# Causal masks of the single diagonal score pieces: from TensorE's accumulation to a table that VectorE adds while it takes the maximum

**Profiler page.** One profiled execution on the slowest core, in us unless ns is written; L12 is line 12 of the kernel. 1 busy time (PEld: TensorE's weight loads), 2 busy tenths in 40 slices (PEclk: granted clock), 3 DMA queues, 4 the chain that ended last, 5 costly groups with the idle time before them and its releaser, 6 DMA issues. The chain is left out here.

```text
span 837.7 us, 16430 instructions
## 1 busy us (share of the span) xinstructions
PE 754.6 (90%) x5261; PEld 451.0 (54%) x5261; DVE 576.6 (69%) x1083; ACT 417.4 (50%) x586; POOL 152.6 (18%) x247
## 2 busy tenths in 40 slices
PE   2899999999968989989989889889989889889898
PEld 2688888888844444444444444444444444433686
DVE  1666666566567678778788777788688778751475
ACT  2213333333330556656566656656556566578332
POOL 3002112212230111211211212202112212211220
PEclk9899999999975699999999999999999999999899
DMA  9403233224739225625616625517517427000244
GB/s 293 160 26 118 96 102 125 88 90 130 163 91 197 66 34 65 97 34 64 89 30 72 80 39 72 76 31 84 72 24 95 62 36 96 3 2 1 88 163 150
DMA packets 44738, 71.24 MB, mean 85 GB/s; under 512 B 10372, under 2 KB 27988, under 8 KB 44652
## 3 DMA queue, kind: packets, MB, share of 16 engines
q1 hardware_dynamic: 44636, 67.60, 41.7%
q0 software_dynamic: 64, 3.15, 0.9%
HBM read 47.46 MB, written 24.12 MB: 85 GB/s over the span
## 5 line engine op out<-in xcount | busy, mean ns | idle before, releaser
L1125 DVE TENSOR_REDUCE top<-psum 128x1 f32<-128x512 f32 (+3 forms) x608 | 370.0, 657 | 93.2 <-PE psum L989 57.1
L938 ACT ACTIVATE prob<-psum 128x1024 f32<-128x1024 f32 (+1 forms) x256 | 244.8, 971 | 178.9 <-PE psum L1011 177.8
L989 PE MATMUL psum<-kT,qT 60*128 60x512 f32 (+3 forms) x768 | 200.2, 416 | 33.8 <-DVE top L1125 29.4
L1028 PE MATMUL psum<-prob,vq 128*32 128x512 f32 (+3 forms) x1536 | 169.0, 512 | 4.9 <-ACT oT L917 3.7
L1011 PE MATMUL psum<-qT,kT 63*128 63x512 f32 (+3 forms) x768 | 151.5, 411 | 12.1 <-ACT prob L938 9.7
L895 POOL TENSOR_SCALAR_AFFINE_SELECT prob<-prob 128x512 f32<-128x512 f32 x128 | 80.5, 634 | 440.5 <-ACT prob L938 213.2
L989 PEld LDWEIGHTS psum<-kT,qT 60*128 60x128 f32 x768 | 105.8, 196 | 94.0 <-DVE top L1125 73.7
L1011 PEld LDWEIGHTS psum<-qT,kT 63*128 63x128 f32 x768 | 73.3, 192 | 136.7 <-ACT prob L938 91.9
L975 PE MATMUL psum<-mask_k,mask_q 64*128 64x128 bf16 (+1 forms) x704 | 96.3, 275 | 6.7 <-DVE top L1125 4.6
L302 POOL TENSOR_TENSOR part<-full,part 128x512 fp32r<-128x512 f32 x32 | 41.2, 1289 | 190.8 <-ACT part L298 190.6
L615 PE MATMUL psum<-wt_hi,xT_hi 128*128 128x512 f32 x256 | 73.1, 407 | 1.3 <-DVE wt_lo L698 1.3
(11 more groups left out here) (89 smaller groups left out, 568.2 us busy)
## 6 DMA issues: line engine op xcount, KB each, us to landing
kT<-k_scratch SPq DMA_DIRECT2D x96, 128.0 KB
qT<-q_scratch SPq DMA_DIRECT2D x96, 128.0 KB
q_scratch<-part SPq DMA_DIRECT2D x32, 256.0 KB, 2.2
k_scratch<-part SPq DMA_DIRECT2D x32, 256.0 KB, 2.2
xt<-_attn_hidden_states_dram SPq DMA_DIRECT2D x16, 256.0 KB, 2.7
xc<-_attn_hidden_states_dram SPq DMA_DIRECT2D x16, 256.0 KB, 2.7
out_dram<-y SPq DMA_DIRECT2D x16, 256.0 KB, 2.0
kT<-alibi_scratch SPq DMA_DIRECT2D x32, 96.0 KB
```

What stands on the lines that cost most here:

```text
L938: act.activation(prob[u % NPROB][:, 2 * j:2 * j + 2, 0:w], src[:, :, 0:w], ACT.Exp).then_inc(exp_done, 1)
L989: mm = pe.matmul(rring[banks[g]][:, x * w:(x + 1) * w], qT[s][rows, p, qb * P:(qb + 1) * P], kT[s][rows, p, kc * CW:kc * CW + w], start=no ...
L1028: mm = pe.matmul(out_t[32 * h:32 * h + 32, q0 - CW * c:q0 - CW * c + w], vq[s][:, kb, h, :], prob[u % NPROB][:, h, 0:w], start=(u == first ...
L1125: v.tensor_reduce(dst, src, AX.X, ALU.max).then_inc(red_done, 1)
```

**Starting point.**

- time, median of 3 (lowest to highest): 844.28 us (842.39 to 845.08)
- profiled execution: its time, its span: 839.49 us, 837.7 us
- TensorE matmul (PE) busy: 754.6 us, 90%
- TensorE weight load (PEld) busy: 451.0 us, 54%
- VectorE (DVE) busy: 576.6 us, 69%
- ScalarE (ACT) busy: 417.4 us, 50%
- GpSimd (POOL) busy: 152.6 us, 18%
- L1125, DVE, maxima: x608, 370.0 us busy, 93.2 us idle before
- L975, PE, all mask matmuls: x704, 96.3 us busy

**Computes.**

```python
xn = _layernorm(x)
qkv = clip(einsum('bsd,ed->bse', xn, w_qkv), -8, 8); q, k, v = split(qkv, 3)
q, k = layer_norm(q, ...), layer_norm(k, ...)            # then 32 heads of 16
scores = einsum('bqhd,bkhd->bhqk', q, k) * scale + slopes * (key_pos - query_pos)
scores = where(key_pos <= query_pos, scores, -inf)
attn = einsum('bhqk,bkhd->bqhd', softmax(scores), v)
out = x + einsum('bsd,ed->bse', attn, w_out) * silu(ffn(xn))
```

**Modification.** For slots with one diagonal piece the mask matmuls go, and the piece's own matmul releases VectorE. GpSimd writes once, in the projection stage, a table `causal` of 128 x 512 floats: zero, and -1e30 for future keys in the last 128 columns. For these slots VectorE's `tensor_reduce` becomes a `tensor_tensor_reduce`: it adds the table's last `w` columns to the bank, writes the sum back to the same bank, and puts the maximum of each row in `top`. A semaphore increment stands ahead of it. Diagonal slots with several pieces keep their masks on TensorE.

```diff
@@ project_stage, GpSimd
                 quad_in.convert_alibi(pool)
+                pool.memset(causal[:, :], 0.0).then_inc(causal_set, 1)
+                pool.wait_ge(causal_set, 1)
+                pool.affine_select(out=causal[:, :], in_=causal[:, :], compare_op=ALU.is_ge, fill=MASKED, base=CW - P,
+                                   pattern=[[-1, CW]], channel_multiplier=1).then_inc(causal_set, 1)
                 pool.memset(ones[:, :], 1.0).then_inc(quad_in.ones_set, 1)
@@ attend_stage, TensorE, maxima_slot
-                                           kT[s][rows, p, kc * CW:kc * CW + w], start=not several, stop=not diag or several and x == n - 1)
-                            if x == n - 1 and (several or not diag):
+                                           kT[s][rows, p, kc * CW:kc * CW + w], start=not several, stop=x == n - 1)
+                            if x == n - 1:
                                 mm.then_inc(red_out[g], 1)
-                    if diag and not several:
-                        for j in range(2):
-                            for g in range(2):
-                                mm = mask(j, g, rring[banks[g]][:, w - P:w], P, False, j == 1)
-                                if j == 1:
-                                    mm.then_inc(red_out[g], 1)
@@ attend_stage, VectorE, maxima
                         src = rring[banks[g]][:, 0:n * w]
+                        if n == 1 and kc == qb // 4:
+                            v.sem_inc(slot_seen, 1)
+                            v.tensor_tensor_reduce(src, src, causal[:, CW - w:CW], 1.0, MASKED, ALU.add, ALU.max,
+                                                   top[:, g, p, e:e + 1]).then_inc(red_done, 1)
+                            continue
                         if n == 1:
                             dst = top[:, g, p, e:e + 1]
```

More of the change, by code:

```diff
@@ L228, in build @@
         mask_k = [sb(f"mask_k{i}", [P, 2, 2 * P], BF16) for i in range(2)]
+        causal = sb("causal", [P, CW], F32)
         qT0 = sb("qT0", [P, 2, S], F32R)
@@ L234, in build @@
         quad_in = QuadLoads(sem, scratch, alibi, alibi_r, ones, low)
-        project_stage(nc, sem, bank, turner, quad_in, v_all, z_all, ident, mask_q, mask_k, qT0, kT0, ones,
+        project_stage(nc, sem, bank, turner, quad_in, v_all, z_all, ident, mask_q, mask_k, causal, qT0, kT0, ones,
                       x_in, w_qkv, q_w, q_b, k_w, k_b, lora_a, lora_b, ffn_w, ffn_bias, lora_w)
@@ L252, in build @@
         wo_lo = qT[1][:, :, :].rearrange("p a (b d) -> p (a b) d", d=D)
-        attend_stage(nc, sem, psum, bank, turner, quad_in, qT, kT, v_all, ident, mask_q, mask_k, attn, w_out, wo_hi, wo_lo, stage)
+        attend_stage(nc, sem, psum, bank, turner, quad_in, qT, kT, v_all, ident, mask_q, mask_k, causal, attn, w_out, wo_hi, wo_lo, stage)
         combine_stage(nc, sem, bank, x_in, wo_hi, wo_lo, z_all, at, staged, stage, ident, out)
@@ L372, in load_rows, with project_stage @@
                     .then_inc(self.ones_in, 16)
-def project_stage(nc, sem, bank, turner, quad_in, v_all, z_all, ident, mask_q, mask_k, qT0, kT0, ones,
+def project_stage(nc, sem, bank, turner, quad_in, v_all, z_all, ident, mask_q, mask_k, causal, qT0, kT0, ones,
                   x_in, w_qkv, q_w, q_b, k_w, k_b, lora_a, lora_b, ffn_w, ffn_bias, lora_w):
@@ L399, in project_stage @@
         rs = sb("rs", [P, 3], F32)
+        causal_set = sem("causal_set")
         consts = sem("consts")
@@ L759, in _, with attend_stage @@
                 groups(v, body)
-def attend_stage(nc, sem, psum, bank, turner, quad_in, qT, kT, v_all, ident, mask_q, mask_k, attn, w_out, wo_hi, wo_lo, stage):
+def attend_stage(nc, sem, psum, bank, turner, quad_in, qT, kT, v_all, ident, mask_q, mask_k, causal, attn, w_out, wo_hi, wo_lo, stage):
     with ExitStack() as ctx:
@@ L792, in attend_stage @@
         unit_seen = sem("unit_seen")
+        slot_seen = sem("slot_seen")
         masked = sem("masked")
```

**Predicted.** The prediction took TensorE as the fullest engine in the attention stage, with its waits for banks VectorE holds. 844 us less 26 gained plus 13 of waiting gave 831, said as 832 us, range 814 to 856 us.

**Outcome.** Slower: a run takes 4.4% more time than it did.

The changed kernel takes 879.69 us (median of 4 runs, 877.16 to 889.14) against 844.68 us for the kernel before, a ratio of 1.0436 with a 95% interval of 1.035 to 1.0522. It is slower by 35.0 us where 832 us were forecast. Ratios and their intervals here are taken over the runs in the faster of two states, so they can differ a little from the ratio of two medians.

What follows compares the result with a forecast made beforehand.

Steps and rivals of the forecast that it cites:

- TensorE's gain: Attention stage: removing four mask matmuls shortens TensorE's queue by 0.2 us in each of 128 slots, 26 us in all.
- VectorE's cost: Attention stage: 256 x 0.1 = 26 us more VectorE time; about half, 13 us, comes back to TensorE as waiting.
- each bank comes free later: PSUM banks in attention: VectorE's added time fits its idle time but delays every bank; about 13 us returns as TensorE waiting.
- the writing-out: Behind each VectorE pass: writing out the row maximum costs an estimated 0.1 us, between nothing and 175 ns.
- The rival named in the prediction: Attention stage: pass takes twice the reduction, adds about 30 us, VectorE becomes the limit, near 875 us; chance of slower 0.25.
- The table on GpSimd: The causal table on GpSimd: built once, off the path, with no time added to the sum.

**Why the prediction was wrong.**

**The main cause: VectorE's loop outgrew what the engine keeps of its program.** The prediction counted matmuls, passes and waits; for instructions that must be fetched it had no term. The change turns one VectorE instruction into three (increment with the wait, pass, accumulator read), so the loop over three quads has 326 instructions where it had 230. At each of the three jumps back VectorE then stood still for 7.47, 10.62 and 8.40 us, released by no engine, and TensorE stood still with it, waiting for banks. After each stall TensorE's granted clock was 0.50 to 0.56 over the next 10 us. Moving the same loop along the stream, by 57 idle increments at a place where VectorE waits anyway, took the time from 879.69 to 848.14 us: 31.5 us of the 35.0. The converse holds too: the kernel before, with idle increments alone that make its loop as long and let it begin at the same place, had the same three stalls (28.7 us) and took 903.6 us; with that long loop moved it had none and took 871.74 us. Without the stalls the time, 848.14 us, lies within the range of 814 to 856 us that was forecast.

The instruction queue is where this can be read. Its packets have 8 KB (0.27 MB in 33); what one packet brings is called a block here. In the changed kernel the trace has packets on it in every turn of the loop, the first within the stall, the second within it or just behind it, and the last ones after about 130 VectorE instructions each; by their times the loop began some 28 instructions before the end of a block and so touched four. Moved by 57 it touches three by the same count, and after a packet 6 to 7 us behind the first jump back none comes until the loop has ended, as in the kernel before. That four blocks and the next one are more than VectorE holds is my reading of this; no run varied the place step by step.

The Trainium skill's page "Runtime: NRT & Kernel Launch", in its section "Instruction fetch mechanics", says that a taken branch whose target isn't in the engine's window forces a fetch before execution can go on. The trace agrees, with 26.5 us in three jumps. The section gives blocks of 16 KiB, 256 instructions; here VectorE's fetches came about every 130 instructions and with packets of 8 KB, so the measurement decides.

**TensorE's gain was taken as 26 us; it was 10 to 16 us.** The prediction gave each of 128 slots 0.2 us, an estimate from two slots of the timeline in which the four mask matmuls took 0.29 and 0.62 us. Without these masks and with the plain reduction the kernel took 833.86 us (10.4 us less), and with one idle increment in addition 828.76 us (15.3 us less). These totals carry differences of the granted clock. At the full clock the length of a quad can be read from where its two halves of maxima are combined, one instruction a quad (start us). Two in a row, in turn from the kernel before, the kernel without these masks, the same with one increment, and the changed kernel without stalls; the granted clock between the two is 1.00 each time:

```profile
458.36 0.18 DVE L1131 TENSOR_TENSOR top<-top 128x16 f32<-128x16 f32 x1
489.83 0.17 DVE L1131 TENSOR_TENSOR top<-top 128x16 f32<-128x16 f32 x1
...
490.43 0.17 DVE L1125 TENSOR_TENSOR top<-top 128x16 f32<-128x16 f32 x1
520.90 0.18 DVE L1125 TENSOR_TENSOR top<-top 128x16 f32<-128x16 f32 x1
...
457.63 0.18 DVE L1128 TENSOR_TENSOR top<-top 128x16 f32<-128x16 f32 x1
488.46 0.17 DVE L1128 TENSOR_TENSOR top<-top 128x16 f32<-128x16 f32 x1
...
466.42 0.18 DVE L1141 TENSOR_TENSOR top<-top 128x16 f32<-128x16 f32 x1
497.64 0.17 DVE L1141 TENSOR_TENSOR top<-top 128x16 f32<-128x16 f32 x1
```

The quads take 31.47, 30.47, 30.83 and 31.22 us; other quads of each kernel at the full clock agree within 0.05 us. So the masks are worth 1.0 us a quad, 16 us over 16 quads as an estimate, and with the totals 0.08 to 0.125 us for each slot. The 512 small matmuls were busy for 58.6 us in the kernel before, so most of that ran beside other matmuls or in time in which TensorE would have waited for a bank; which of the two is not shown.

**VectorE's cost was taken as 13 us; it was 11 to 19 us.** By the totals it is 14 to 19 us (848.14 us less 833.86 or 828.76 us); at the full clock it is some 0.7 us a quad (31.22 less 30.47), 11 to 12 us over 16 quads as an estimate, and about half of that came with the increment alone. The changed kernel's trace has more quads at a lower granted clock, six at 0.90 against two in either kernel without these masks, which fits the rest of the totals. That each bank comes free later was right, and the size was near, but partly by luck. The prediction took 26 us of VectorE time and let half come back; VectorE was busy for 583.6 us against 567.2 us without masks and with the plain reduction, which is 16 us more, and most of it came back. Pass and accumulator read of the changed kernel without stalls, on the timeline:

```profile
375.75 0.14 DVE L1126 DVE_READ_ACCUMULATOR2_ANT top<- 128x1 f32 x1
375.75 0.73 DVE L1126 CUSTOM_DVE_ANT_0 psum<-psum,causal 128x512 f32<-128x512 f32 x1
376.39 0.14 DVE L1126 DVE_READ_ACCUMULATOR2_ANT top<- 128x1 f32 x1
376.39 0.73 DVE L1126 CUSTOM_DVE_ANT_0 psum<-psum,causal 128x512 f32<-128x512 f32 x1
```

The next pass starts together with the read of the one before, so a 512-column piece takes 0.64 us (376.39 - 375.75), against 0.60 us for reductions back to back (two of 0.685 us take 1.29). The bank comes free at the end of the read, where the trace has the semaphore's increment, 0.64 + 0.14 = 0.78 us after the pass began, 0.1 us later than with the reduction. The Trainium skill's page "VectorE: DVE Perf Modes", section "Two Vector instructions with no wait between them", says that an operation which also writes out its accumulator is two instructions; the trace has 256 such reads of 141 ns. The prediction knew of the writing-out and priced it, but didn't ask what a second instruction does to the length of the loop.

**The rival named in the prediction had the time and not the mechanism.** It put about 875 us on a pass that takes twice the reduction and makes VectorE the limit. The pass took 719 ns, not twice 685, and in the changed kernel as first built VectorE was busy for 77.35 us of 110, less than the 86.48 us before. A time that fits says nothing for the cause.

**The table on GpSimd was off the path, as predicted.** The fourth slot behind the first split of maxima started at 248.85 us, against 249.19 us before.

With the stalls gone, gain and cost nearly cancel: 848.14 against 844.07 us, within the interval of no difference. At the full clock a gain of some 0.3 us a quad is left (31.47 less 31.22), 4 to 5 us over 16 quads as an estimate, where 13 us were forecast.

**What to carry to other kernels.**

Before an instruction in a hardware loop is replaced by one that expands to several, count the engine's instructions in the loop's body, before and after, and look for idle time released by "issue" just behind the jump back, and for packets on the instruction queue inside the loop. Here the place of the long loop in the stream decided whether it stalled, not its length alone; a few idle instructions at a place where the engine waits anyway are a cheap trial (31.5 us here). When work moves from one engine to another, price the part to be removed by leaving it out alone: here that was 10 to 16 us, and the most that the change could bring. And compare stretches at the same granted clock before a few microseconds are put down to an instruction: by the totals one idle increment ahead of each of a quad's 16 reductions seemed free, by the quads it cost some 0.35 us a quad.

**What the runs showed of the hardware.**

- A jump back cost 7 to 11 us although one packet of instructions took about 0.9 us. In the stretches that hold the first two stalls (380 to 390 us and 487 to 498 us) the DMA engines were 0.98 and 0.83 busy, and the first packet started 4 and 9 us after the branch. That the fetch queued behind these transfers fits, but no run moved them away.
- Idle increments are not free where they stand on the path: 57 of them held up VectorE for 5.99 us at the start of the stage, 0.1 us each. Put where VectorE waits for a DMA they held nothing up: the next work there began at 21.4 us, against 21.3 us in the kernel before.
- The changed kernel without stalls still had a lower clock in every second quad. Busy time by stretches of a quad, granted clock third from the end:

```profile
395.00:427.00 32.00, 28.21 (x224) 13.15 (x226) 26.43 (x68) 19.89 (x26) 5.99 (x10) 1.00 0.48 61
427.00:460.00 33.00, 29.41 (x212) 13.15 (x213) 25.02 (x62) 19.32 (x24) 5.22 (x9) 0.90 0.50 62
460.00:492.00 32.00, 28.17 (x222) 13.20 (x226) 26.45 (x68) 19.90 (x26) 6.04 (x10) 1.00 0.47 62
492.00:525.00 33.00, 29.47 (x212) 13.15 (x205) 25.04 (x62) 19.34 (x24) 5.16 (x9) 0.90 0.46 61
```

  Its quads at the full clock took 31.2 us by the trace, those between them 33.7 us; the kernel before took 31.5 us at the full clock and had fewer quads below it. Over whole executions, two of the ten had a granted clock of 0.949 and 0.951 and took 839.02 and 837.57 us; the kernel before took 841.55 and 844.07 us at 0.950 and 0.951. So at an even clock the change would gain some 0.3 us a quad. What makes the clock fall in these quads was not tried.
